# Moving twenty of the wavelet pyramid's thirty-two closing additions from VectorE to GpSimd

**Trace summary.** The page is one execution under the profiler, slowest core; times in us unless marked ns, Lnnn a source line. Parts: engine busy times, 40 slices in busy tenths (PEclk is TensorE's granted clock), DMA queues, the critical chain, the costliest instruction groups (busy, mean ns, idle before and its releaser), DMA issues.

```text
span 1118.7 us, 28050 instructions
## 1 busy us (share of the span) xinstructions
PE 1017.4 (91%) x11330; PEld 920.7 (82%) x11330; DVE 950.6 (85%) x2130; ACT 618.9 (55%) x1271; POOL 316.7 (28%) x212
## 2 busy tenths in 40 slices
PE   0699999999999999999897999899989999899786
PEld 0699999999899999999785888687768777787564
DVE  7478877878588876998896788899999999999997
ACT  5423254324523354214564777677876777777765
POOL 0244113430244113441230444332322232223100
PEclk9999999999999999999998999999998999999989
DMA  9665078623975079600007000002442344441245
GB/s 385 253 229 200 1 303 326 230 85 123 363 255 185 19 301 340 239 22 1 1 2 290 13 1 1 1 1 114 151 151 83 144 151 151 124 179 62 91 188 226
DMA packets 27452, 167.40 MB, mean 150 GB/s; under 512 B 3168, under 2 KB 3296, under 8 KB 11872
## 3 DMA queue, kind: packets, MB, share of 16 engines
q1 hardware_dynamic: 23904, 141.04, 34.6%
q10 hardware_dynamic: 3456, 25.17, 5.5%
HBM read 107.47 MB, written 58.72 MB: 149 GB/s over the span
## 4 chain that ended last, share of the span: by engine, by line
PE 50%; DVE 39%; ACT 4%; issue 4%; POOL 1%; DMA 1%; SPq 0%; DVEq 0%; ACTq 0%; POOLq 0%
PE ps L392 9%; PE ps L393 9%; PE ps L394 9%; PE ps L421 6%; DVE conv_mem L1174 5%; PE ps L529 4%; DVE x L1179 4%; DVE x L1170 4%; PE ps L541 4%; DVE x L1257 4%; DVE work L1225 4%; DVE work L1231 3%; DVE x L1243 3%; DVE bst L982 2%; PE ps L554 2%
## 5 line engine op out<-in xcount | busy, mean ns | idle before, releaser
L392 PE MATMUL ps<-Whi,conv_mem 128*128 128x128 f16 x2048 | 345.6, 220 | 10.7 <-DVE conv_mem L954 6.7
L393 PE MATMUL ps<-Wlo,conv_mem 128*128 128x128 f16 x2048 | 345.6, 220 | 0.0
L394 PE MATMUL ps<-Whi,conv_mem 128*128 128x128 f16 x2048 | 345.5, 220 | 0.0
L852 POOL TENSOR_TENSOR conv_mem<-x,conv_mem 128x512 f16<-128x512 f32 x128 | 148.4, 1160 | 310.9 <-ACT conv_mem L743 310.9
L392 PEld LDWEIGHTS ps<-Whi,conv_mem 128*128 128x128 f16 x2048 | 201.2, 98 | 11.7 <-DVE conv_mem L954 6.8
L393 PEld LDWEIGHTS ps<-Wlo,conv_mem 128*128 128x128 f16 x2048 | 201.3, 98 | 0.0
L394 PEld LDWEIGHTS ps<-Whi,conv_mem 128*128 128x128 f16 x2048 | 201.3, 98 | 0.0
L832 POOL TENSOR_TENSOR conv_mem<-conv_mem 128x1161 f16<-128x1161 f32 x31 | 71.9, 2320 | 237.2 <-ACT conv_mem L645 198.7
L529 PE MATMUL ps<-cst,work 128*128 128x256 f32 x512 | 138.7, 395 | 0.0
L541 PE MATMUL ps<-boxm,conv_mem 128*128 128x256 f16 x1024 | 134.2, 275 | 0.0
L976 DVE SCALAR_TENSOR_TENSOR x<-ps,small,x 128x1024 f32<-128x1024 f32 x64 | 82.2, 1284 | 53.7 <-PE ps L394 53.3
(11 more groups left out here) (213 smaller groups left out, 1913.8 us busy)
## 6 DMA issues: line engine op xcount, KB each, us to landing
x<-x_pairs SPq DMA_DIRECT2D x32, 1024.0 KB, 6.8
out<-x SPq DMA_DIRECT2D x32, 1024.0 KB, 5.4
x_dram<-x ACTq DMA_DIRECT2D x24, 1024.0 KB, 7.7
x<-x_dram SPq DMA_DIRECT2D x24, 1024.0 KB, 6.4
conv_mem<-x_blocks SPq DMA_DIRECT2D x32, 580.5 KB, 3.9
work<-x_blocks SPq DMA_DIRECT2D x32, 580.5 KB, 3.9
x<-coeff SPq DMA_DIRECT2D x8, 1024.0 KB, 8.1
cst<-const SPq DMA_DIRECT2D x1, 1282.0 KB, 22.0
```

Source lines behind the costliest of these rows:

```text
L392: mm(o, xh, Whi[:, d, :], start=d == 0, stop=False)
L393: mm(o, xh, Wlo[:, d, :], start=False, stop=False)
L394: last = mm(o, xl, Whi[:, d, :], start=False, stop=d == 3)
L852: gp.tensor_tensor(xlo[n % 4].rearrange("p r w -> p (r w)"), X[1 - n // C % 2][:, n % C, :, :].rearrange("p r w -> p (r w)"), xhi[n % 4].r ...
```

**Timings so far.**

| | us |
|---|---|
| median of three runs | 1119.83 |
| the profiled execution, its own time | 1120.53 |
| span of its profile | 1118.7 |
| PE busy (share of the span) | 1017.4 (91%) |
| DVE busy | 950.6 (85%) |
| ACT busy | 618.9 (55%) |
| POOL busy | 316.7 (28%) |

**Reference program.**

```python
x = x + conv3x3(_gn(x), weight) + bias        # 32 -> 32 channels
x = x + spectral_conv(_gn(x))                 # 32 x 32 modes, inverse real FFT
x = x + box_filter_17x17(_gn(x))
x = x + wavelet_pyramid(_gn(x), levels=3)     # the change acts here

def wavelet_pyramid(x, levels):               # K = outer([.25, .5, .25])
    for level in range(levels):
        sh, sw = H // 2**level, W // 2**level
        low = conv(x[:, :, :sh, :sw], K, zero padding)[:, :, ::2, ::2]
        x[:, :, :sh//2, :sw//2] = low
    return x
```

**Modification.** GpSimd's loop over the 128 channels gets the closing addition in front of a channel's subtraction, at lag 9 of the group (so in the step in which VectorE does `columns_end` for the group two later). It does so as long as its loop has steps left, which is the case for groups 0 to 19 of 32; VectorE leaves these out, and keeps groups 20 to 31 at lag 11. A wait orders VectorE's additions behind those of GpSimd. The operations, their shapes and the tiles are the same.

```diff
@@ gpsimd
+            def pyramid_add(m):
+                pool.wait_ge(S["l3_placed"], m + 1)
+                pool.wait_ge(S["left_added"], 2 * m + 2)
+                for r, level in enumerate((L1, R)):
+                    xo = X[1 - m // 8 % 2][0:64, 4 * (m % 8):4 * (m % 8) + 4, r, 0:128]
+                    last = gp.tensor_tensor(xo, xo, level[m % 3][0:64], ALU.add)
+                last.then_inc(S["wave_added"], 1)
+
             for n in range(C * B):
+                m = group_at(n, 9, 9)
+                if m is not None:
+                    pyramid_add(m)
                 pool.wait_ge(S["xhi_ready"], n + 1)
@@ vector
             def pyramid_add(m):
                 dve.wait_ge(S["l3_placed"], m + 1)
                 dve.wait_ge(S["left_added"], 2 * m + 2)
+
+                dve.wait_ge(S["wave_added"], m)
                 for r, level in enumerate((L1, R)):
                     xo = channels4(m)[0:64, :, r, 0:128]
                     last = v.tensor_tensor(xo, xo, level[m % 3][0:64], ALU.add)
                 last.then_inc(S["wave_added"], 1)
+
+            def added_by_pool(m):
+                return 41 + 4 * m + 9 < C * B
@@
                     m = group_at(n, lag, last_lag)
-                    if m is not None:
+                    if m is not None and not (stage is pyramid_add and added_by_pool(m)):
                         stage(m)
```

**Predicted.** The prediction took VectorE, busy 97.3 of 100 us, to set the pace: 38 us removed, less 22 of new stalls and 6 of waiting for TensorE, gives about 10 us gained, so 1110 us, range 1096 to 1127.

**Effect.** New time over old: 1.012, so slower.

The changed kernel takes 1133.4 us, the median of three runs (1133.37 to 1133.75), against 1119.83 us: 1.012 times as long, with a 95% interval of 1.01 to 1.014. It is slower by 13.6 us.

A forecast was written before the change was run, and what follows sets the result against it.

The forecast's parts named there:

- What was taken off VectorE: Two closing additions in each of twenty groups, 0.952 us each and never waited for, leave VectorE: at most 38 us.
- The 6 us: Deduction from the gain because TensorE, idle only 6% of the stretch, would make VectorE wait in its heavy steps.
- Who takes the room: TensorE, busy 94 of 100 us, was expected to be unable to follow all of the gain; 6 us taken off.
- That the two engines don't run side by side on SBUF operands: VectorE and GpSimd hold each other up on SBUF operands, while VectorE operations that read PSUM go on undisturbed.
- The size of the stall: New VectorE stall at `columns_end` behind GpSimd's additions: 1.1 us a group, 22 us in all.
- The 2.3 us for the pair: GpSimd's two additions should take about 2.3 us, once in four steps, and fit between two of its subtractions.
- The strongest way to the other side: `columns_end` stands still for all 2.3 us of GpSimd's pair: 46 us of stalls against 38 removed, 1128 us; slower had 0.25.

**Why the prediction was wrong.**

The forecast was a gain of about 10 us (1110 us); the kernel lost 13.6 us (1133.4 us). Main cause: GpSimd's two additions were put in the step of `columns_end`, where VectorE needs SBUF operands, and there they cost more than their removal from VectorE is worth. With the additions left out on both engines the kernel took 1107.4 us, so the removal is worth 12.6 us; with VectorE's additions kept and an extra pair of GpSimd operations in the same place it took 1140.5 us, so the pair costs 20.5 us there. The difference is 7.9 us; the real additions are longer than that extra pair, and their step of 4.79 against 4.55 us adds 20 x 0.24 = 4.8 us. Sum: 12.7 us, against the 13.6 measured.

**What was taken off VectorE: right on the engine, wrong on the path. This is the step that failed.** The prediction counted 38 us of additions, ahead of which VectorE never sat idle, and took off 6 us, because TensorE would make VectorE wait. The 38 us did leave the engine: with the additions left out on both engines VectorE was busy 912.9 us instead of 950.6. But this run gained 12.6 us, so 25 us and not 6 were lost on the way. That VectorE never sat idle ahead of the additions says nothing of what ends next behind them; `sums_low`, two operations later, began only 0.36 us after ScalarE's result was there (831.10 and 831.46 us in the kernel before). The 6 us are the term that turned the sign: 12.6 gained less 22 of stalls would have been a forecast of 9 us slower. VectorE at 97.3 us busy of 100 was read as the engine that sets the pace. Part of this busy time was itself standing still behind GpSimd (a 16-element operation took 1.13 us, and the large operations of `columns_start` and `columns_end` took 1.78 us each against 1.2 at the end of the kernel, where GpSimd has no work left), and an engine can be this busy while another chain through the same steps is nearly as long.

**Who takes the room: ScalarE, not TensorE.** In the step without the closing addition VectorE's `sums_low` stood 1.37 us for ScalarE, which worked its queue there without a gap from 882.26 to 884.96 us. Over the whole span this idle time went from 22.2 to 48.5 us with the change, and to 47.7 us where the additions were only left out. The waits of `spec_add` for TensorE, which the prediction named, went from 5.9 to 7.0 us with the change, and to 5.7 us where the additions were only left out. ScalarE is busy 55% of the span, which hides that in one step of four its in-order queue (a spectral column, three pyramid copies, a square, then the high part that VectorE needs) is as long as the step. The step shortened by 0.33 us. The next shortened by 0.26, because GpSimd's subtraction began earlier there and `columns_start` stood less behind it (1.53 us instead of 1.78). That ScalarE's queue sets the step is read from the trace; no run shortened this queue.

**That the two engines don't run side by side on SBUF operands: right.** VectorE's 8-element addition took 1.24 us where it had taken 0.16, until the end of GpSimd's first addition, and operations that read PSUM ran at their old 0.73 and 0.68 us beside the second. The Trainium skill says the same, in SBUF — State Buffer, section Who interferes with whom: a VectorE instruction with two SBUF inputs and a GpSimd instruction that reads SBUF exclude each other for a whole instruction. The trace agrees, both ways: GpSimd's first addition took 2.25 us where one alone takes 1.25, because VectorE's large operation had got in.

**The size of the stall: right for the step, somewhat small for the whole.** 1.1 us a group was forecast, 22 us in all, and no working was given for the 1.1. The step of `columns_end` grew by 1.09 us. Measured against the run with the additions left out, GpSimd's pairs cost 1133.4 - 1107.4 = 26.0 us. By the lengths of the steps in the two traces, eighteen of the twenty pairs cost about 1.08 us each, 19 us together; the other two fell beside the chain of small operations of an image's statistics and cost about 3 us each. The operation that stood was not the large one of `columns_end` that the forecast named but the 8-element one behind it, so the close match is in part luck.

**The 2.3 us for the pair: close, but not the time that counts.** The pair takes 2.50 us undisturbed and 3.47 us in the place of the change. The added microsecond pushes it up to GpSimd's next subtraction: in one group subtraction and pair fill 873.78 to 878.36 us without a gap, and the next subtraction follows 0.2 us later, so the stretch reaches the following step. With the 8-element addition moved one step later it stood 1.68 us there and the kernel took 1136.7 us; with it left out `right` stood in its place and the kernel took 1129.7 us.

**The strongest way to the other side: right in the sign, not in the way.** It had `columns_end` stand still for the whole pair, 46 us of stalls against 38 us removed. That didn't happen: the large operation of `columns_end` went between subtraction and pair and kept its length (1.78 us). The time passed beyond its 1128 us because the 38 us were never there to be had.

**The place decides.** With the same pair on GpSimd two steps later, where VectorE has no pyramid stage, the kernel took 1117.2 us: faster than before by 0.2% (ratio 0.9978, 0.9966 to 0.999), and 16 us less than in the place of the change.

**What to carry to other kernels.**

Before an operation is moved off the busiest engine, go through the step that it leaves and ask which engine's in-order queue ends next, and how long its result had been ready (0.36 us in this case); here 38 us of the busiest engine's time were worth 12.6 us. Work on GpSimd that reads SBUF belongs beside VectorE operations that read PSUM, with room behind it: count its whole unbroken run, with the neighbours in its own queue, and not only what was added. And a row whose mean time jumped names the operation that stood, not the one to mend: removing it moved the stall on to the next.

**What the runs showed of the hardware that was not expected.**

The two engines' turns are not simply in order of arrival. VectorE's operation that stood behind GpSimd's subtraction went ahead of the addition queued behind it (it ended at 876.01 us, 1.07 us after the subtraction), and GpSimd then waited. But behind the pair it was the other way: with the 8-element addition moved, it stood from 880.05 us, the pair ended at 880.58, and GpSimd's next subtraction went first, until 881.69; `right` fared the same with that addition left out. What decides between the two was not tried and stays open.

A stall doesn't scale with the operation that suffers it: 8 elements per partition stood 1.24 us, and two operations of 16 elements in the chain of an image's statistics took 1.19 and 1.18 us, one behind each of GpSimd's additions. Every small operation on SBUF in such a chain can pay for a whole operation of GpSimd.

```profile
839.49 2.48 POOL L853 TENSOR_TENSOR x<-x,work 64x512 f32<-64x512 f32 x2
...
839.60 1.19 DVE L1216 TENSOR_TENSOR st<-st 128x16 f32<-128x16 f32 x1
...
840.82 1.18 DVE L1217 TENSOR_SCALAR st<-st 128x16 f32<-128x16 f32 x1
```

The second of them has one SBUF tensor as input. The Trainium skill, SBUF — State Buffer, section Who interferes with whom, counts `tensor_scalar` among those that can take the shared pair of ports, in a mode that uses two of them; the 1.18 us agree, and so do the 2.38 us of the two operations of `right` that took 1.00 where GpSimd was still.
